# One program in place of stages: feed-forward pieces two tiles behind attention, weights quantised beside it

## The edit

The three stages become one block with one list of slots, written out in full for every engine. A slot is one step of attention (256 of them) and, from slot 64 on, half a pair of feed-forward chunks (another 256), so that feed-forward of a tile runs beside attention of the tile two later; slots 0 to 63 have no feed-forward work and the last 64 or so no attention. The sums of absolute weights (ACT, slots 1 to 30) and the cut to three values (DVE, slots 16 to 63) go into the first 64 slots, in chunks of 512, and each of the three matrices is loaded twice. Feed-forward works on 256 tokens at a time: a matmul of up or gate moves 256 columns instead of 512, and two chunks share a bank. The banks: three and later two for projections (before four), two for scores, one for the values' sums (before two), two for the output of feed-forward (before four), and one for up, gate and the transposes of feed-forward until attention has ended, three afterwards (before four). The float16 remainder of the hidden values goes from DVE to POOL, the sigmoid becomes a hyperbolic tangent, half of the layer norms go from DVE to ACT, and X is loaded again for the residual instead of staying in SBUF. parts has two buffers instead of four. Every probability block is turned by transposing DMAs, as before; the function that would turn some on PE (BY_PE) has no slots.

```diff
...
-LAG = 3
-TURNED = 4
-BANKS = 4
...
+LAG = 3
+LEAD = 2
+BY_PE = 0
+PROBS, PARTS, TURNED = 4, 2, 4
+
+HT = 2
+HALVES = 2 * NM
+PAIRS = FC // 2
+ALL_PAIRS = HALVES * PAIRS
+HELD = 4
+DOWN_LAG = 2
+FF_FIRST = LEAD * UNITS
+TAIL = ALL_UNITS + LAG + 2
+END = FF_FIRST + 2 * (ALL_PAIRS + DOWN_LAG) + 8
...
+    BANK.append(_n % 3 if _n <= THREE else [b for b in (0, 1) if b != (BANK[-1] if BANK[-1] < 2 else BANK[-2])][0])
...
+def ff_jobs_at(s):
+
+    jobs = []
+    for half in range(HALVES):
+        for t in range(HT):
+            if s == ff_first_slot(half) - HT + t:
+                jobs.append(("FT", half * HT + t))
+    q, odd = divmod(s - FF_FIRST, 2)
+    if 0 <= q < ALL_PAIRS:
+        jobs.append(("G" if odd else "U", q))
+    return jobs
...
+        if _s < TAIL:
+            FF_BANK.append(2)
+        else:
+            FF_BANK.append([3, 4, 2][_n % 3])
...
-        attention(nc, X, ident, minus_half, weights, w_up_in, w_up, partial,
-                  x, w_qkv, w_out, b_out, cos_t, sin_t, bands, ident_in)
-        ffn(nc, X, ident, minus_half, weights, partial, w_gate, w_down, out)
...
+        J_ps = [ps(f"J{b}") for b in range(3)]
         S_ps = [ps("S0"), ps("S1")]
-        O_ps = [ps("O0"), ps("O1")]
-        J_ps = [ps(f"J{b}") for b in range(BANKS)]
...
+        O_ps = ps("O")
+        Y_ps = [ps("Y0"), ps("Y1")]
+        FF_ps = [J_ps[0], J_ps[1], J_ps[2], S_ps[0], S_ps[1]]
...
+        def ff_emptied(engine, job):
+
+            kind, n = job
+            if kind == "FT":
+                at_least(engine, xT_lo_done, n + 1)
+            elif kind == "U":
+                at_least(engine, su_done, n + 1)
+            elif kind == "G":
+                at_least(engine, hid_done, n + 1)
+
+        def sum_chunks_at(s):
+
+            return [c for c in range(3 * CHUNKS) if s == 1 + c * 5 // 8]
+
+        def cut_chunks_at(s):
+            return [c for c in range(3 * CHUNKS) if s == 16 + c]
...
+            def hidden_low(q):
+                pool.wait_ge(h_hi_done, q + 1)
+                pool.tensor_tensor(h[:, q % HELD, 1, :], hid[:, q % 2, :], h[:, q % HELD, 0, :],
+                                   ALU.subtract).then_inc(h_lo_done, 1)
...
+            def gate_curve(q):
+
+                act.wait_ge(up_done, q + 1)
+                at_least(act, hid_done, q - 1)
+                nc.scalar.activation(sig[:, q % 2, :], FF_ps[FF_BANK[FF_NUMBER[("U", q)]]][:], ACT.Tanh,
+                                     scale=sig_scale[:]).then_inc(sig_done, 1)
...
+            def ff_work(job):
...
+                if FF_PRIOR[n] is not None:
+                    ff_emptied(pe, FF_JOBS[FF_PRIOR[n]])
...
+                w = up_q if kind == "U" else gate_q
+                for a in range(2):
+                    c = 2 * pair + a
+                    for k in range(DC):
+                        for part, xT in enumerate((xT_hi, xT_lo)):
+                            e = pe.matmul(dst[:, a * HT * P:(a + 1) * HT * P], w[:, k, c * P:(c + 1) * P],
+                                          xT[:, half % 2, k, :],
+                                          start=(k == 0 and part == 0), stop=(k == DC - 1 and part == 1))
+                e.then_inc(up_done if kind == "U" else gate_done, 1)
...
+            for s in range(END):
+                if 1 <= s <= BY_PE:
+                    transpose_probs(s - 1)
+                if s + 2 < ALL_UNITS:
+                    score(s + 2)
+                for kind, g, tile, chunks in pieces_at(s):
+                    fill(kind, g, tile, chunks)
+                if 0 <= s - LAG < ALL_UNITS:
+                    weighted_values(s - LAG)
+                q, t = divmod(s - FF_FIRST, 2)
+                if 0 <= q - DOWN_LAG < ALL_PAIRS:
+                    down(q - DOWN_LAG, t)
+                for job in ff_jobs_at(s):
+                    ff_work(job)
...
```

More of the change, by code:

```diff
@@ L107 @@
 ]
-BEFORE = ([("T", k) for k in range(DC)]
+BEFORE = ([("T", t) for t in range(TT)]
           + [("Q", 0), ("K", 0), ("V", 0), ("Q", 1), ("K", 1)])
[L110 to L143, removed]
@@ L199, in attention, with tile_of, pieces_at @@
-def attention(nc, X, ident, minus_half, weights, w_up_in, w_up, partial,
-              x, w_qkv, w_out, b_out, cos_t, sin_t, bands, ident_in):
+SUM_SLOTS = {12: 0, 22: 1, 32: 2}
+def tile_of(kind, idx, i):
+    if kind == "Y" or (kind, idx) == ("OT", 3):
+        return i - 1
+    if kind == "T" or kind == "V" and idx == 0 or kind in ("Q", "K") and idx <= 1:
+        return i + 1
+    return i
+def pieces_at(s):
+    i, u = divmod(s, UNITS)
+    if i > NM:
+        return []
+    pieces = [(kind, idx, tile_of(kind, idx, i), chunks) for kind, idx, chunks in FILLER[u]]
+    sums = [("M", SUM_SLOTS[s], 0, ())] if s in SUM_SLOTS else []
+    return sums + [p for p in pieces if 0 <= p[2] < NM and not (i == 0 and (p[2] < 0 or p[:3] in PREPARED))]
@@ new lines @@
+PREPARED = [(kind, idx, 0) for kind, idx in BEFORE]
+JOBS = list(PREPARED)
+ENDS = [[] for _ in range(END)]
+STARTS = [[] for _ in range(END)]
+for _s in range(END):
+    for _p in pieces_at(_s):
+        if _p[:3] not in JOBS:
+            JOBS.append(_p[:3])
+            STARTS[_s].append(_p[:3])
+        if _p[3] in ((), ) or _p[3][-1] == TT - 1:
+            ENDS[_s].append(_p[:3])
+NUMBER = {job: n for n, job in enumerate(JOBS)}
+assert [j for e in ENDS for j in e] == JOBS[len(BEFORE):]
+ENDED = {job: s for s, e in enumerate(ENDS) for job in e}
@@ new lines, in last_with_three_banks, with ff_first_slot @@
+def last_with_three_banks():
+    return max(n for n, job in enumerate(JOBS) if job in PREPARED or ENDED[job] <= FF_FIRST - 6)
+THREE = last_with_three_banks()
+BANK, PRIOR = [], []
+for _n in range(len(JOBS)):
+    BANK.append(_n % 3 if _n <= THREE else [b for b in (0, 1) if b != (BANK[-1] if BANK[-1] < 2 else BANK[-2])][0])
+    PRIOR.append(max((m for m in range(_n) if BANK[m] == BANK[_n]), default=None))
+def ff_first_slot(half):
+    return FF_FIRST + 2 * PAIRS * half
+def ff_jobs_at(s):
[8 more added lines that the diff above has]
+    return jobs
@@ new lines @@
+FF_JOBS, FF_BANK, FF_PRIOR = [], [], []
+for _s in range(END):
+    for _job in ff_jobs_at(_s):
+        _n = len(FF_JOBS)
+        FF_JOBS.append(_job)
+        if _s < TAIL:
+            FF_BANK.append(2)
+        else:
+            FF_BANK.append([3, 4, 2][_n % 3])
+        FF_PRIOR.append(max((m for m in range(_n) if FF_BANK[m] == FF_BANK[_n]), default=None))
+FF_NUMBER = {job: n for n, job in enumerate(FF_JOBS)}
+def at_least(engine, semaphore, value):
+    if value > 0:
+        engine.wait_ge(semaphore, value)
@@ L411, in row @@
-            def row(t, n):
-                return t[bass.ds(n, 1)].rearrange("a p k -> (a p) k")
+            for t in range(TT):
+                load_x(0, t)
+            sp.dma_start(ident[:], ident_in).then_inc(ident_loaded, 16)
+            for part in range(3):
+                sp.dma_start(W[:, part], w_qkv[part].rearrange("(c p) n -> p c n", p=P)).then_inc(w_in[part], 16)
+            sp.dma_start(cosT[:], cos_t[0]).then_inc(table_in, 16)
+            sp.dma_start(sinT[:], sin_t[0]).then_inc(table_in, 16)
@@ L414, in _ @@
+            sp.dma_start(band[:], bands[1]).then_inc(band_in, 16)
+            sp.dma_start(band0[:], bands[0]).then_inc(band_in, 16)
+            for m in range(2):
+                load_for_sum(m)
+            for t in range(TT):
+                load_x(1, t)
             spill_q(0, 0)
@@ L421, in _ @@
             pack_k(0, 1)
-            macro_tile(0, FIRST)
-            for i in range(1, NM - 1):
-                macro_tile(i, MIDDLE)
-            macro_tile(NM - 1, LAST)
+            sp.dma_start(Wo[:], w_out.rearrange("(c p) n -> p c n", p=P)).then_inc(wo_in, 16)
+            for s in range(END):
+                i, u = divmod(s, UNITS)
+                if BY_PE <= s < ALL_UNITS:
+                    turn(s)
+                for move, g, ahead in moves.get(u, ()):
+                    if i + ahead < NM and s >= 2:
+                        move(i + ahead, g)
+                if u == 19 and i + 1 < NM:
+                    load_tables(i + 1)
+                for m in range(2, 3 * PIECES):
+                    if s == max(1 + 2 * m * 5 // 8 - 2, 0):
+                        load_for_sum(m)
+                for m in range(3 * PIECES):
+                    if s == 16 + 2 * m - 3:
+                        load_for_cut(m)
+                if 22 <= u < 22 + TT and i + 2 < NM:
+                    load_x(i + 2, u - 22)
+                if u in (2, 14) and 1 <= i <= NM:
+                    for t in range(HT):
+                        load_x1(i - 1, (0 if u == 2 else HT) + t)
+                for half in range(HALVES):
+                    for t in range(HT):
+                        if s == ff_first_slot(half) + 2 * (PAIRS + DOWN_LAG) + t + 3:
+                            store(half * HT + t)
+            for k in range(2 * TT):
+                sp.wait_ge(stored[k], 16 * (NM // 2))
         @block.gpsimd
```

(203 more changed lines are left out.)

1135 lines of the change are left out of this document (430 added, 705 removed).

## The computation

```python
h = layernorm(x)
q, k, v = split(h @ W_qkv)                       # 16 heads, head dim 32
q, k = rope(q), rope(k)
s = where((j <= i) & (j >= i - 128), q @ k.T / sqrt(32), min)
a = softmax(s) @ v
x = x + layernorm(a @ W_out + b_out)

def ternary(w):
    scale = mean(abs(w)) + 1e-8
    return clip(round(w / scale), -1, 1) * scale
h = layernorm(x)
y = (silu(h @ ternary(W_up).T) * (h @ ternary(W_gate).T)) @ ternary(W_down).T
x = x + layernorm(y)
```

## Baseline

| what | before |
|---|---|
| median of 3 runs | 1574.18 us (1573.29 to 1575.99) |
| profiled execution | 1572.07 us, span 1570.3 us |
| PE busy | 1337.6 us, 85% |
| DVE busy | 1078.8 us, 69% |
| ACT busy | 725.6 us, 46% |
| POOL busy | 497.0 us, 32% |
| DMA | 164.62 MB; queue q1 busy for 46.1% of 16 engines' span |

### Profiler output for the unedited kernel

One profiled execution on the slowest core, in us unless ns is written; L12 is line 12 of the kernel. 1 busy time (PEld: TensorE's weight loads), 2 busy tenths in 40 slices (PEclk: granted clock), 3 DMA queues, 4 the chain that ended last, 5 costly groups with the idle time before them and its releaser, 6 DMA issues. The chain is left out here.

```text
span 1570.3 us, 23805 instructions
## 1 busy us (share of the span) xinstructions
PE 1337.6 (85%) x7942; PEld 732.5 (47%) x7942; DVE 1078.8 (69%) x2567; ACT 725.6 (46%) x1410; POOL 497.0 (32%) x594
## 2 busy tenths in 40 slices
PE   3678979988897897888540799999999999999995
PEld 2355646555564655555320344444444444444442
DVE  3678979888897888889729545646465555556553
ACT  1465766667666666756535223232322323232321
POOL 2535664655656456565320000102010101101011
PEclk9888989999998999999675899999999999999998
DMA  9588889889898879889834000000000000000000
GB/s 349 143 176 173 169 194 178 160 184 187 167 171 189 178 155 189 171 169 179 160 139 184 0 1 0 28 1 28 0 28 1 0 28 0 28 1 28 1 28 27
DMA packets 363769, 164.62 MB, mean 105 GB/s; under 512 B 293632, under 2 KB 348160, under 8 KB 362624
## 3 DMA queue, kind: packets, MB, share of 16 engines
q1 hardware_dynamic: 363648, 163.11, 46.1%
HBM read 64.42 MB, written 25.17 MB: 57 GB/s over the span
## 5 line engine op out<-in xcount | busy, mean ns | idle before, releaser
L587 ACT ACTIVATE prob<-prob,peak 128x256 f32<-128x256 f32 x512 | 230.6, 498 | 180.1 <-DVE peak L709 178.9
L883 PE MATMUL J<-xnT,weights 128*128 128x512 f32 x512 | 257.9, 630 | 7.9 <-ACT xnT L571 7.9
L709 DVE CUSTOM_DVE_ANT_0 prob<-S,band,neg_score_scale 128x256 f32<-128x256 f32 x512 | 226.4, 479 | 35.1 <-DMA band<-in_bands 23.8
L1127 DVE SCALAR_TENSOR_TENSOR su<-U,sig 128x512 f32<-128x512 f32 x128 | 88.5, 692 | 198.6 <-ACT sig L1063 196.8
L718 DVE SCALAR_TENSOR_TENSOR parts<-prob,parts 128x512 f16<-128x512 f32 x256 | 209.8, 820 | 19.3 <-ACT parts L595 19.1
L1063 ACT ACTIVATE sig<-U,sig_scale 128x512 f32<-128x512 f32 x128 | 88.1, 688 | 231.3 <-PE U L1205 231.3
L1205 PE MATMUL U<-xT_hi,up_q 128*128 128x512 f16 x512 | 194.6, 380 | 0.0
L1205 PE MATMUL U<-xT_lo,up_q 128*128 128x512 f16 x512 | 194.6, 380 | 0.0
L1216 PE MATMUL Y<-down_q,h_hi 128*128 128x512 fp8e4 x512 | 194.1, 379 | 0.5 <-DVE h_lo L1138 0.5
L1205 PE MATMUL G<-xT_hi,gate_q 128*128 128x512 f16 x512 | 194.0, 379 | 0.0
L1205 PE MATMUL G<-xT_lo,gate_q 128*128 128x512 f16 x512 | 194.0, 379 | 0.0
(11 more groups left out here) (122 smaller groups left out, 1980.6 us busy)
## 6 DMA issues: line engine op xcount, KB each, us to landing
spill<-split SPq DMA_DIRECT2D x64, 256.0 KB, 2.6
Qp<-spill SPq DMA_DIRECT2D x128, 128.0 KB, 2.8
Kp<-spill SPq DMA_DIRECT2D x128, 128.0 KB, 2.9
out_x<-o_sb SPq DMA_DIRECT2D x8, 1024.0 KB, 4.3
X<-in_x SPq DMA_DIRECT2D x1, 6144.0 KB, 25.7
weights<-parts SPq DMA_TRANSPOSE x256, 3.2
Kc<-Kp SPq DMA_DIRECT2D x32, 128.0 KB, 3.0
w_gate_here<-in_w_gate SPq DMA_DIRECT2D x2, 2048.0 KB, 9.7
```

Of the source, the lines that this page charges most:

```text
L587: e = nc.scalar.activation(prob[:, u % 4, h, :], prob[:, u % 4, h, :], ACT.Exp, bias=peak[:, u % 4, h:h + 1], scale=-1.0)
L709: e = nc.vector.tensor_tensor_reduce(out=prob[:, u % 4, h, :], in0=S_ps[u % 2][:, h * 2 * P:(h + 1) * 2 * P], in1=(band0 if first_tile els ...
L883: e = pe.matmul(dst[:], W[:, s, c, g * P:(g + 1) * P], xnT[:, c, :], start=(c == 0), stop=(c == DC - 1))
L1127: nc.vector.scalar_tensor_tensor(su[:, c % 2, :], U_ps[c % 2][:], H_SCALE / XN_SCALE ** 2, sig[:, c % 2, :], ALU.mult, ALU.mult).then_inc( ...
```

## Measured

Run time went down by 3.1%.

| what | before | after |
|---|---|---|
| median | 1575.09 us | 1527.39 us |
| ratio | | 0.969 (95% interval 0.967 to 0.971) |
| span of the profiled execution | 1570.3 us | 1525.3 us |
| PE busy | 1337.6 us | 1337.3 us |
| DVE busy | 1078.8 us | 970.8 us |

The medians are of four executions each. The kernel became faster by 47.7 us, some 3%, where 97 us were forecast; the time lies inside the range given. PE is busy for the same time as before, so in the sum the whole gain is PE's idle time, 233 us before and 188 us after. The equal sums hide a shift: in the first 64 slots PE's busy time rose from 153.8 to 182.1 us, at a granted clock of 0.80 instead of 0.90, and in the rest it fell by as much.

The account below looks back on a forecast made before the run. PE's work was taken as the bound, no matrix columns being removed: start-up 62, first 64 slots 235, 192 slots 981, feed-forward alone 174, end 15, giving 1467, plus some 10 us of waits: 1477 us, range 1425 to 1550.

Parts of the forecast that it names:

- the first 64 slots: Attention with quantising on DVE and 25 MB of weight loads beside the transposing DMAs, no feed-forward: about 235 us.
- start-up: Kernel start until the first transposing DMA: about 62 us.
- PE as the bound where attention and feed-forward both run: Middle 192 slots: PE's unchanged work sets the pace, 5.11 us a slot, 981 us.
- 10 us of waits: Where feed-forward has one PSUM bank and the projections two: some 10 us of waits added to the sum.
- 114 had been estimated: Up and gate in feed-forward: a second 256-column matmul adds 0.114 us, against half of 0.212.
- The single bank as a way to a slower kernel: Middle slots: up and gate wait for each other's reading, 5.8 us a slot, 1610 us in all; chance of slower 0.06.
- Feed-forward alone and the end: Last 64 slots without attention at 2.72 us, 174 us, then 15 us for the end.
- the 660 us of feed-forward work: Feed-forward's PE work, 645 us and the part before 903, over 256 slots: 2.58 us a slot.
- the 0.13 us added for narrower matmuls: Feed-forward slots: 16 up and gate matmuls of 256 columns add about 0.13 us a slot.
- The forecast's own two terms: DMA work in the first 64 slots: transposes filling 86%, starting 2.82 us apart, and weight loads of about 103 us.
- priced at 40 us: Quantising on DVE in the first 64 slots: 13.3 us a matrix, 40 us.

## Review

### Why the forecast had the right side and twice the gain

**The main cause of the measured outcome.** PE is busy for 1337 us in both kernels, and feed-forward now fills the time in which attention left it idle and in which weights were quantised with nothing beside: from block 64 on, the kernel before needed 1328 us and the changed one 1189.5 (1525.3 - 335.8), 138 us less. (Block n is the block of probabilities that slot n turns; a slot is one step of attention and, from slot 64 on, half a pair of feed-forward chunks.) Some 97 us of that are lost again in the first 64 slots: they took 184.3 us and now take 281.3; start-up gives 3.6 us. 138.4 - 97.0 + 3.6 = 45.0 us, the difference of the spans. Three quarters of the loss is the quantising put beside attention: with its loads, sums and cuts taken out, these slots took 206.7 us and the kernel 1452.7 us, 74.7 us less than the changed kernel's 1527.4. What stays of the 97 is 22 us; two banks for the values' sums and four parts buffers took 6.4 us off these slots and 8.8 off the median.

**PE as the bound where attention and feed-forward both run: right, but the number came out by luck.** The forecast took 5.11 us of PE work a slot, 981 us for 192 slots, and 10 us of waits, 991 in all; measured were 990, PE busy 95%. PE's work was 940 us, 4.90 a slot, and its idle time 50: one error of 41 us and one of 40 cancelled. Two readings go with the smaller work. A matmul of 256 columns follows the one before after 109 ns (16 in 1.75 us), half of the 512-column one's 216 (8 in 1.73 us), where 114 had been estimated. And the granted clock was 1.00 here and 0.93 in attention before: a float32 matmul of 512 columns took 597 ns on average, against 630. How much of the 41 us each of them gave was not tried.

**The single bank as a way to a slower kernel: not by the way described.** It was to make up and gate wait for each other and the middle slots take 5.8 us. PE waited 1.2 us in all for the reading of up's result; ACT and DVE have the 3.4 us of attention and down work between up and gate to read the bank. But the transposes of the feed-forward's input go through the same bank, and the up or gate behind them waited for DVE's reading 24 times, 34.6 us in all. That is most of the 50 us of idle time, and the forecast's 10 us for all waits of this kind was too little. A second bank for these transposes was not tried.

**Feed-forward alone and the end: 10 us short.** 174 + 15 us were forecast and 199 measured. A slot cost 2.61 us, less than the 2.72 taken (the 660 us of feed-forward work behind it were read too low, PE was busy for 676.5 us from 876.9 to 1554 us of the kernel before, and the 0.13 us added for narrower matmuls did not appear); but the output projection of the last tile, 15.2 us of float32 matmuls on PE, falls into this stretch and was left out of the sum.

**The first 64 slots: the step that failed.** The sum had 235 us for them; they took 281.3. Those 46 us are the error of the forecast, 48 in the spans; start-up, 54.5 us for 62, and the 10 us at the end nearly cancel. Set against the 184.3 us of before, 235 left 51 us for the quantising and nothing for the new schedule. Three things made it too small; they overlap, and their sizes do not add up to the 46:

- *The DMA engines.* The forecast's own two terms add up to more than its 235: transposes each 2.82 us at a share of 86% are 155 us in 64 slots, and the loads 103, together 258. Both were fair. The share of 0.95 over 281.3 us is 267 us of DMA work, and 171 with the raw loads narrowed to 8 columns, so the loads were 96. With only DVE's cuts narrowed, DVE was busy for 193 us, as the forecast assumed (64 x 2.40 + 40), and these slots took 261.9 us at a DMA share of 0.99.
- *The cuts on DVE.* They were priced at 40 us and cost 83.6. With each narrowed to 8 columns they cost 42.3 us, and these slots took 19.4 us less.
- *Attention itself.* With no quantising at all these slots took 206.7 us and not 184.3: 22 us that the forecast did not have.

**Why the cuts cost twice their price.** The price was read from the old quantising stage, 13.3 us a matrix in operations of up to 8192 columns. In chunks of 512 beside attention a column still costs 0.52 and 1.04 ns in the two operations (8192 columns took 4486 and 8752 ns, 512 columns alone 473 and 751), and each operation about 0.21 us besides. The 96 operations are thus 38 us of columns, 20 us of fixed cost, and 25 us of something else.

**The something else is POOL.** The cuts took 473 and 751 ns where no POOL operation ran beside them, and 1396 and 1096 ns where POOL was busy for four fifths of their time or more. With POOL's work on q and k in these slots narrowed to 8 columns, the means fell from 761 and 980 ns to 474 and 823, which is 21 of the 25 us, and the kernel took 1514.8 us, 12.6 us less. An 8-column cut, 0.22 us alone, took up to 1.24 us. The Trainium skill (SBUF — State Buffer, Terms) describes a port pair that DVE and GpSimd share as an exclusive lock, held for a whole instruction while the loser blocks; the trace agrees: of the 96 cuts of 8 columns 21 took over 0.4 us, and these ended some 25 ns after the end of a POOL operation that had begun before them.

**DVE and DMA hold the stretch in turn.** With the raw loads narrowed and DVE's work kept, the kernel took 1508.5 us: slots 0 to 31 fell from 142.3 to 125.7 us, slots 32 to 63 only from 139.0 to 137.1, DVE busy 96% there. With the cuts narrowed instead, it took 1508.3 us, slots 32 to 63 fell from 139.0 to 125.5, and the DMA share there was 0.95. Each alone gives 19 us. The cuts, the loads and ACT's absolute sums narrowed together give 49, and all of it taken out gives 75: taking one load away left the other.

**What stays open.** Without quantising, and with two banks for the values' sums and four parts buffers again, the first 64 slots still took 3.13 us each against 2.88. The projections have three banks instead of four there, and the layer norm's transposes go by token tile instead of by column chunk; neither was tried alone. Nor were ACT's absolute sums, which were narrowed only together with the rest.

### What to carry to other kernels

When work moves from a stage of its own into the gaps of another, price it in the pieces in which it will run and on the engine that will run it: its fixed cost an operation and its collisions there, not the time of the wide operation it replaces. Then add up each engine's work in the stretch and hold the forecast against the largest sum: here the DMA engines' own terms made 258 us where 235 were forecast. A prologue in which DVE and the DMA engines are already at 83% pays for what is put there nearly in full: here 84 us of cuts on DVE, 96 us of loads on the DMA engines and the absolute sums on ACT cost 75 us together. A long wait of PE on one buffer is no proof that a second buffer helps: two banks for the values' sums in place of one moved a wait of 59.1 us to other places and changed the time by 2.4 us, less than the noise.

### What the runs showed of the hardware that was not expected

- DVE's comparison (tensor_scalar) of 128 x 8 elements, float32 to float8, took 207 to 1244 ns, 218 with no POOL operation beside it; its mean of 552 ns was set by what POOL did, not by its size. Narrowing such operations is no way of removing them in an experiment.
- Not every DVE operation suffers: the values' sums (tensor_reduce from PSUM) took 427 ns without POOL and 420 ns beside it, and feed-forward's product with up 688 ns in both cases; the float16 remainder of the blocks took 688 ns without and 923 ns with POOL busy beside it.
- The granted clock, a mean over stretches at its two levels (1.2 and 2.4 GHz, 0.5 and 1.0), was 0.74 to 0.84 in the first 64 slots with PE busy 58 to 69%, 0.90 there before the change with PE busy 83%, and 1.00 from 400 to 1512 us with PE busy 95%.
